# Rows of the last mixture: indirect stores and plain loads in place of plain stores and indirect loads

## What was changed

For the last mixture each tile's result is written by an indirect DMA from POOL (`pool_put`) straight to the places of its tokens in `ys`, which now has one row for each pair of token and choice, ahead of them one block of 128 rows that takes the tiles' unused rows. The destinations `DST` come from a third column block in the matmul that inverts the sorting (`r_inv`), and from three more VectorE operations. The post stage then reads each group with one plain DMA of 256 KB from SP (`sp_got`) into one of eight buffers `ROWS`, which lie where the weights `WX` were. The first mixture keeps plain stores and indirect gathers. The digits of all engines in the phase `last` are laid anew; those of phase `one` are extended for five more steps.

```diff
...
 NX = 4
 EARLY = (2, 3)
 LEFT = 5
+PUT = (2, 3)
+NU = 8
 T0 = tuple(sum(TLS[:k]) for k in range(len(TLS) + 1))
 WE_N = 512 + 4 + 128
...
-    def __init__(self, nc, name, dmas=1, slots=NS, ended=None):
-        old = ended.sems if ended else []
-        self.sems = old + [nc.alloc_semaphore(f"{name}{s}") for s in range(len(old), slots)]
+    def __init__(self, nc, name, dmas=1, slots=NS, ended=None, over=()):
+        old = [(sem, 16 * ended.dmas * NR) for sem in ended.sems] if ended else list(over)
+        self.sems = [sem for sem, _ in old] + [nc.alloc_semaphore(f"{name}{s}") for s in range(len(old), slots)]
         self.dmas, self.slots = dmas, slots
-        self.base = [16 * ended.dmas * NR for _ in old] + [0] * (slots - len(old)) if ended else [0] * slots
+        self.base = [n for _, n in old] + [0] * (slots - len(old))
     def inc(self, G):
         return self.sems[G % self.slots], 16
...
 class PlaceBufs:
-    def __init__(self, m, m2, ht, tiles):
+    def __init__(self, m, m2, ht, tiles, put):
         n = 2 * ht
         self.row = m("prow", 128 * n, BF16)[:, :].rearrange("p (j r) -> p j r", j=n)
         self.tile = m2("ptile", tiles * n, BF16)[:, 0:tiles * n].rearrange("p (j q) -> p j q", j=n)
-        self.id = m2("pid", 2 * tiles * n, BF16)[:, 0:2 * tiles * n].rearrange("p (j a q) -> p j a q", j=n, a=2)
+        self.a = 3 if put else 2
+        self.id = m2("pid", self.a * tiles * n, BF16)[:, 0:self.a * tiles * n].rearrange("p (j a q) -> p j a q", j=n, a=self.a)
 def build(nc, x, ctx, ctxk, itok, cst, col, row, wa, ws, wf, wf2, wx, wl, wl2, x1, ys, yf, pos, out):
...
         GK = [keep(f"GK{h}", 2 * most[h])[:, 0:2 * most[h]] for h in range(NH)]
         EID = [keep(f"EID{h}", 2 * most[h] + 7, I32)[:, 0:(2 * most[h] + 7)] for h in range(NH)]
         INV = [keep(f"INV{h}", 2 * most[h] + 7, I32)[:, 0:(2 * most[h] + 7)] for h in range(NH)]
+        DST = [keep(f"DST{h}", TLS[NH + h], I32)[:, 0:TLS[NH + h]] for h in range(NH)]
         r0 = keep.at
         RB = [RouteBufs(Area(nc, r0, 2688, f"k{k}"), HTS[k], TLS[k]) for k in range(2 * NH)]
         keep.at += 4 * 2688
...
         XB = [CrossBufs(Area(nc, a0 + s * size, AS, s)) for s in range(NS)]
         WX = nc.alloc_sbuf_tensor_at("WX", [128, 4096], F32, offset=a0)
         CF = nc.alloc_sbuf_tensor_at("CF", [128, 4096], F32, offset=a0 + 4 * 4096)
-        PB = [PlaceBufs(Area(nc, w0 - 4 * 4096, 4096, f"k{k}"), Area(nc, a0 + 4 * 4096, 4096, f"k{k}"), HTS[k], TLS[k]) for k in range(2 * NH)]
+        PB = [PlaceBufs(Area(nc, w0 - 4 * 4096, 4096, f"k{k}"), Area(nc, a0 + 4 * 4096, 4096, f"k{k}"), HTS[k], TLS[k], k in PUT) for k in range(2 * NH)]
         spare = Area(nc, w0 - 4 * 768, 768, "")
         PGb = spare("PGb", 4 * 32)[:, :].rearrange("p (j c) -> p j c", c=2)
         POSb = spare("POSb", 2 * 32, I32)[:, 0:2 * 32]
...
         MB = [MoeBufs(Area(nc, b0 + s * bsize, BS - VS - W, s), "e") for s in range(NS)]
         WB = [TileBufs(Area(nc, b0 + s * bsize, BS - VS - W, s), Area(nc, b0 + (s + 1) * bsize - 512 * NX, 128 * NX, s)) for s in range(NS)]
         GZ = [v3(Area(nc, b0 + s * bsize + 4 * (BS - VS - W), W, f"q{s}")("gz", W)[:, :], NT) for s in range(NS)]
+        ROWS = [WX[:, 512 * i:512 * i + 512].rearrange("p (t k d) -> p t k d", t=NT, k=2) for i in range(NU)]
         W2 = {"f": WX, "g": X1f}
         PSt = es.enter_context(nc.psum_tensor("PS", [128, 8, 512], F32))
...
         l_out = Load(nc, "out", NG)
         l_wt = Stream(nc, "l_wt", 1, 2 * NS, l_e)
         l_wx = Stream(nc, "l_wx", 1, NX * NS)
-        l_y = Stream(nc, "l_y", 1, 2 * NS)
+        l_y = Stream(nc, "l_y", 1, 2 * NS, over=[(l.sem, 16 * l.dmas) for l in (l_cst, l_wa0, l_wa1, l_ws, l_vec)] + [(ea.sem, 1)])
+        l_put = Stream(nc, "l_put", 1, 2 * NS)
         l_pgw, l_back = Load(nc, "pgw", NH), Load(nc, "back", 4 * NH)
         l_x1 = [Load(nc, f"x1_{k}", HTS[k] // NT) for k in range(NH)]
         l_gz = Stream(nc, "l_gz", 1, NS, l_ci)
+        l_rows = Stream(nc, "l_rows", 1, NU, over=[(l_y.sems[i], l_y.base[i] + 16 * len(range(i, T0[NH], NU))) for i in range(NU)])
...
                 for t in range(NT):
                     j = k0 + 2 * t + k
                     gk = GK[h][:, j:j + 1] if y == "g" else PGb[:, 2 * (NT * G + t) + k, 1:2]
-                    i = e.scalar_tensor_tensor(out=acc[:, t, :], in0=GOT[G % 2][:, t, k, :], scalar=gk, in1=acc[:, t, :], op0=ALU.mult, op1=ALU.add)
+                    rows = ROWS[G % NU] if y == "g" else GOT[G % 2]
+                    i = e.scalar_tensor_tensor(out=acc[:, t, :], in0=rows[:, t, k, :], scalar=gk, in1=acc[:, t, :], op0=ALU.mult, op1=ALU.add)
                 i.then_inc(*(sig.inc(G, "q_two", y) if k else o.inc()))
-        def pool_got(e, s, G, y):
-            h = half_with(G, y)
-            k0 = 2 * NT * (G - groups_of(h, y)[0])
-            last = 1 if y == "f" else 2 + h
-            if y == "f":
-                e.wait_ge(*bk.now())
-            for q in range(T0[last + 1] - 2 * NS, T0[last + 1]):
+        def pool_got(e, s, G):
+            e.wait_ge(*bk.now())
+            for q in range(T0[NH] - 2 * NS, T0[NH]):
                 e.wait_ge(*l_y.landed(q))
             if G >= 2:
-                e.wait_ge(*sig.at(G - 2, "q_two", y))
-            elif y == "g":
-                e.wait_ge(*sig.at(NG - 2 + G, "q_two", "f"))
+                e.wait_ge(*sig.at(G - 2, "q_two", "f"))
             for t in range(NT):
                 for k in range(2):
                     if t or k:
                         yield
-                    j = k0 + 2 * t + k
-                    rows, at = (ys[h], POS[h][:, j:j + 1]) if y == "g" else (yf, POSb[:, 2 * (NT * G + t) + k:2 * (NT * G + t) + k + 1])
-                    e.indirect_dma_start(out=GOT[G % 2][:, t, k, :], out_offset=None, in_=rows,
-                                         in_offset=bass.IndirectOffsetOnAxis(ap=at, axis=0)).then_inc(*l_got.inc(G))
+                    j = 2 * (NT * G + t) + k
+                    e.indirect_dma_start(out=GOT[G % 2][:, t, k, :], out_offset=None, in_=yf,
+                                         in_offset=bass.IndirectOffsetOnAxis(ap=POSb[:, j:j + 1], axis=0)).then_inc(*l_got.inc(G))
...
         def dve_post1(e, s, G):
             yield
-            e.wait_ge(*l_got.landed(NG + G))
+            e.wait_ge(*l_rows.landed(G))
             dve_two(e, G, xi(G), "g")
             yield
-        def pool_post1(e, s, G):
-            yield
-            yield from pool_got(e, s, G, "g")
-            yield
...
             k = NH * "fg".index(y) + half
             e.wait_ge(*sig.at(k, "r_ids"))
             for j in range(2 * HTS[k]):
-                i = e.matmul(ps(0, 1)[:, 0:2 * TLS[k]], PB[k].row[:, j, :], PB[k].id[:, j, :, :].rearrange("p a q -> p (a q)"), j == 0, j == 2 * HTS[k] - 1)
+                i = e.matmul(ps(0, 1)[:, 0:PB[k].a * TLS[k]], PB[k].row[:, j, :], PB[k].id[:, j, :, :].rearrange("p a q -> p (a q)"), j == 0, j == 2 * HTS[k] - 1)
             i.then_inc(*sig.inc(k, "r_inv"))
             yield
             e.wait_ge(*sig.at(k, "r_tok"))
...
             e.tensor_scalar(P.id[:, :, 0, :], P.tile, c("part"), None, ALU.mult)
             tv = "p (t k) q -> p t k q"
             e.tensor_tensor(P.id[:, :, 1, :].rearrange(tv, k=2), P.tile.rearrange(tv, k=2), bc(bc(c("iota", 0, HT), 2, 2), 3, TILES),
-                            ALU.mult).then_inc(*sig.inc(k, "r_ids"))
+                            ALU.mult).then_inc(*(o.inc() if k in PUT else sig.inc(k, "r_ids")))
+            if k in PUT:
+                e.tensor_tensor(P.id[:, :, 2, :], P.tile, bc(c("iota", 1, 2 * HT + 1), 2, TILES), ALU.mult).then_inc(*sig.inc(k, "r_ids"))
             yield
             e.wait_ge(*sig.at(k, "r_e2"))
             e.tensor_scalar(R.m, R.e2, 1.0, None, ALU.add).then_inc(*o.inc())
...
             e.wait_ge(*sig.at(k, "r_inv"))
             e.tensor_copy(R.idf, ps(0, 1)[:, 0:TILES]).then_inc(*o.inc())
             e.wait_ge(*o.now())
+            if k in PUT:
+                to, none = R.ge[:, 0:TILES], R.ge[:, TILES:2 * TILES]
+                e.scalar_tensor_tensor(out=to, in0=ps(0, 1)[:, 2 * TILES:3 * TILES], scalar=128.0, in1=R.idf, op0=ALU.mult, op1=ALU.add)
+                e.scalar_tensor_tensor(out=none, in0=ps(0, 1)[:, 2 * TILES:3 * TILES], scalar=0.0, in1=c("iota", 0, TILES), op0=ALU.is_equal, op1=ALU.mult).then_inc(*o.inc())
+                e.wait_ge(*o.now())
+                e.tensor_tensor(DST[half], to, none, ALU.add)
             e.scalar_tensor_tensor(out=inv, in0=ps(0, 1)[:, TILES:2 * TILES], scalar=128.0, in1=R.idf, op0=ALU.mult, op1=ALU.add).then_inc(*sig.inc(k, "r_tok"))
             yield
...
+        def pool_put(e, s):
+            yield
+            for n_, q in enumerate(tiles_of(s, "g")):
+                half, i = part(q) - NH, q - T0[part(q)]
+                e.wait_ge(*sig.at(part(q), "r_tok"))
+                e.wait_ge(*sig.at(q, "t_y"))
```

(97 more changed lines are left out.)

24 lines of the change are left out of this document (removed).

## The computation

```python
def _L1_ffn_ref(x, Wg, W1, b1, W2, b2):
    xs = x.reshape(-1, x.shape[-1])                     # 4096 x 128
    gate_logits = xs @ Wg                               # 8 experts
    weights, sel = jax.lax.top_k(gate_logits, TOP_K)    # TOP_K = 2
    weights = jax.nn.softmax(weights, axis=1)
    h = jax.nn.relu(jnp.einsum('td,edf->etf', xs, W1) + b1[:, None, :])
    out_e = jnp.einsum('etf,efd->etd', h, W2) + b2[:, None, :]
    picked = out_e[sel, tok[:, None]]
    return jnp.einsum('tk,tkd->td', weights, picked)
x = x + _L1_ffn_ref(_layernorm(x), ...)
```

## The kernel as it stood

| | before |
|---|---|
| median of 3 runs | 2206.26 us |
| the profiled execution's span | 2203.8 us |
| TensorE busy | 1897.0 us (86%) |
| VectorE busy | 1541.1 us (70%) |
| ScalarE busy | 1220.5 us (55%) |
| POOL (GpSimd) busy | 931.4 us (42%) |
| chain of waits, share of the span | PE 60%, DVE 16%, ACT 9%, issue 7%, POOL 5%, DMA 2% |

### Profiler output for the unedited kernel

The page is one execution under the profiler, slowest core; times in us unless marked ns, Lnnn a source line. Parts: engine busy times, 40 slices in busy tenths (PEclk is TensorE's granted clock), DMA queues, the critical chain, the costliest instruction groups (busy, mean ns, idle before and its releaser), DMA issues.

```text
span 2203.8 us, 67984 instructions
## 1 busy us (share of the span) xinstructions
PE 1897.0 (86%) x27216; PEld 1567.8 (71%) x27216; DVE 1541.1 (70%) x4317; ACT 1220.5 (55%) x2841; POOL 931.4 (42%) x1140
## 2 busy tenths in 40 slices
PE   6788898999988998899979778869499999999992
PEld 4666676767767777677757567768378888889981
DVE  7478688787887878789757656575597665864332
ACT  6346775577755686557856344434354554444551
POOL 2542336423354333543244535235574222226466
PEclk9999999999999999999999789979799999999996
DMA  4000000000000000000010032787210000107884
GB/s 148 6 6 2 1 2 6 6 1 2 2 6 5 2 2 2 6 6 2 2 40 7 15 79 60 213 167 219 88 37 20 7 7 4 47 23 191 229 226 119
DMA packets 98343, 110.72 MB, mean 50 GB/s; under 512 B 32048, under 2 KB 72496, under 8 KB 97520
## 3 DMA queue, kind: packets, MB, share of 16 engines
q1 hardware_dynamic: 88944, 87.73, 14.4%
q0 software_dynamic: 9088, 18.63, 3.5%
HBM read 89.73 MB, written 16.58 MB: 48 GB/s over the span
## 4 chain that ended last, share of the span: by engine, by line
PE 60%; DVE 16%; ACT 9%; issue 7%; POOL 5%; DMA 2%; POOLq 0%; SPq 0%; DVEq 0%; ACTq 0%
PE PS L2171 6%; PE PS L2150 5%; PE PS L1614 4%; PE PS L701 4%; PE PS L1620 4%; PE PS L1087 4%; POOL GOT L1772 3%; PE PS L1102 2%; PE PS L1076 2%; PE PS L1063 2%; PE PS L1187 2%; DVE mx L1081 2%; PE PS L1094 2%; PE PS L1204 2%; PE PS L1198 2%
## 5 line engine op out<-in xcount | busy, mean ns | idle before, releaser
L2185 ACT ACTIVATE wh<-PS,we 128x128 f32<-128x128 f32 x624 | 172.8, 382 | 188.8 <-PE PS L2150 188.2
L2039 POOL DMA_INDIRECT wx<-x,INV x156 | 151.9, 974 | 195.1 <-PE PS L2162 93.5
L1081 DVE TENSOR_REDUCE mx<-PS 128x8 f32<-128x512 f32 x256 | 174.9, 683 | 65.4 <-PE PS L1076 37.9
L667 POOL TENSOR_TENSOR xrs<-xrs,Cs 128x2 f32<-128x2 f32 x112 | 79.7, 712 | 323.9 <-DVE xrs L659 323.1
L1083 DVE TENSOR_TENSOR P<-PS,mx 128x512 f32<-128x512 f32 x256 | 176.9, 691 | 8.8
L2150 PE MATMUL PS<-wxT,we 128*128 128x128 f32 x1248 | 167.4, 280 | 12.2 <-issue 12.2
L1087 PE MATMUL PS<-Cs,P 128*128 128x128 f32 x1024 | 159.0, 288 | 19.9 <-ACT P L1509 13.9
L1650 ACT ACTIVATE eh<-PS 128x256 f32<-128x256 f32 x256 | 93.5, 384 | 131.1 <-PE PS L1614 129.6
L2150 PEld LDWEIGHTS PS<-wxT,we 128*128 128x128 f32 x1248 | 154.4, 195 | 15.7 <-issue 15.5
L1087 PEld LDWEIGHTS PS<-Cs,P 128*128 128x128 f32 x1024 | 119.7, 146 | 50.3 <-ACT P L1509 22.6
L1614 PE MATMUL PS<-exF,WX 128*128 128x256 f32 x512 | 149.7, 393 | 3.8 <-DVE X L1670 3.5
(11 more groups left out here) (357 smaller groups left out, 5103.8 us busy)
## 6 DMA issues: line engine op xcount, KB each, us to landing
we<-in_wf SPq DMA_DIRECT2D x78, 322.0 KB, 3.8
we<-in_wl SPq DMA_DIRECT2D x78, 322.0 KB, 3.8
yf<-wy SPq DMA_DIRECT2D x78, 64.0 KB
ys<-wy SPq DMA_DIRECT2D x78, 64.0 KB
R<-in_wa SPq DMA_DIRECT2D x1, 3072.0 KB, 14.7
wx<-x,INV POOLq DMA_INDIRECT x156, 4.1
X<-in_x SPq DMA_DIRECT2D x4, 512.0 KB, 14.9
WX<-in_wf SPq DMA_DIRECT2D x1, 2048.0 KB, 7.7
```

The costliest lines, as they stand in the source:

```text
L1081: e.tensor_reduce(A.mx[r], S3, AX, ALU.max).then_inc(*o.inc())
L2039: e.indirect_dma_start(out=WB[s].x[q // NS % NX], out_offset=None, in_=x1[k], in_offset=bass.IndirectOffsetOnAxis(ap=INV[k % NH][:, q - T0 ...
L2185: i = e.activation(B.h[:, 128 * f:128 * f + 128], ps(s, 1)[:, 128 * f:128 * f + 128], ACT.Relu, bias=w[:, 512 + f:513 + f])
```

## A guess before measuring

POOL's issue was taken to bound the last mixture: 140 indirect DMAs at 1.26 us, last put near 2171. The shorter tail gave about 2184 with POOL ahead, about 2193 with its delay; routing added 1 to 2: 2194 us, range 2183 to 2208.

## On the chip

The kernel now needs 0.98% more time.

The kernel became slower: 2226.3 us (2223.83 to 2227.59, 4 runs) against 2204.55 us (2202.49 to 2207.6, 4 runs), a ratio of 1.0098 with a 95% interval of 1.0083 to 1.0112. The profiled execution's span grew from 2203.8 to 2225.4 us, by 21.6. The two traces give three marks by which it can be divided: the start of the last matmul of the last attention (`PS<-Vn,P`), and the starts of the first and the last bias addition `wy` of the last mixture.

The account below looks back on a forecast made before the run.

Parts of the forecast that it names:

- The tail shrinks from 42 us to about 22: After the last result at 2161.8: put 1.3 + 4.1 us, six plain loads, add 1.3, closing 4.2; end about 2184.
- The sum: End of the kernel: about 2184 with POOL ahead; about 2193 with the last put issued near 2171 instead of 2163.
- TensorE sets the pace at 2.0 us a tile, POOL now needs 2 x 1.26 = 2.5 us: Last mixture: a tile's fetch and put take POOL longer than TensorE; fetches 16 tiles ahead hide only 20 us.
- From about 1995 POOL issues 140 DMAs without a stop: Last mixture: 62 fetches and 78 puts at 1.26 us fill 176 us; last put near 2171 instead of 2163.
- puts as work that POOL can do at any time: Last mixture: the sum has 78 puts beside the tiles at 1.26 us each; waits appear only on the slower side.
- The larger routing costs 1 to 2 us: Routing's chain: a third column block in the inversion and three small VectorE operations add 1 to 2 us.
- The new orders move some microseconds either way: Engines' fixed orders: laying them anew may gain or lose some microseconds.
- The way to the slower side: Last mixture: puts waiting in POOL's order hold back fetches, TensorE starves; some 20 us longer, near 2214; slower 0.12.

## Afterwards

### Why the prediction was wrong

The prediction was 2194 us, faster; measured were 2226.3, slower by 1.0%. The tail gave 25.5 us back, and more was lost ahead of it. The main cause is in the mixture: from its first to its last result it took 201.6 us instead of 172.0. Two causes of this are shown, and each is enough by itself: the 78 indirect puts on POOL, and the new orders of the engines (the fixed sequence in which each engine takes the steps of all streams). The runs, in which only the way of storing and the set of orders differ:

| | plain stores | puts |
|---|---|---|
| all orders of before: time, first to last result | 2175.8 us, 170.2 us | 2212.1 us, 202.7 us |
| all orders of after: time, first to last result | 2231.3 us, 202.9 us | 2226.3 us, 201.6 us |

With plain stores the rows stay in tile order, so those two kernels only tell a price. Under the orders of before the puts cost 36 us (2212.1 against 2175.8; 32 by the ratios to the kernel before that ran beside them). Under the orders of after they cost nothing that shows. So for this stretch it doesn't help to take only the puts away, nor to put only the orders back. The second cause is the delay ahead of the mixture, 15.6 us, which the new orders alone bring. With puts the new orders cost 12 to 14 us in all (2226.3 against 2212.1, ratios 1.0098 and 1.0042), and the first result is 15.9 us later (2007.1 against 1991.2).

Step by step:

- *The tail shrinks from 42 us to about 22.* Right in kind, and better than forecast: 16.8 us. The sum counted five further loads at 1.1 to 1.5 us each behind the first. In fact all six loads were issued within 3.4 us, and VectorE waited for the first alone (4.7 us) and then added without a gap for 7.1 us.
- *TensorE sets the pace at 2.0 us a tile, POOL now needs 2 x 1.26 = 2.5 us.* Right that POOL would need more than TensorE, though the 2.0 us came from one stretch of 50 us; over the whole stretch the kernel before took 172.0 / 77 = 2.2 us a tile. The 201.6 us are 2.6 us a tile, which looks like POOL's pace (37 to 40 DMAs in 50 us), but is no proof of it: with plain stores under the same orders it is 202.9 us, while POOL issues 40 DMAs in 100 us.
- *From about 1995 POOL issues 140 DMAs without a stop, so the last put is issued near 2171 instead of 2163.* This is the step that failed. The stretch of the tiles was taken to grow by some 8 to 10 us; it grew by 29.6, and the last put was issued at 2209.7. First, POOL had more left: not 62 but all 78 fetches stood open at 1995 (the kernel before had 65), the first issued at 1995.0, since the attention ended late. 155 periods of 1.26 us from there end at 2190. Second, POOL did stop, for the 20 us from there to 2209.7; its waits for results come to 16.4 us. With puts and all orders of before it is the same: first fetch at 1980.9, last put at 2195.9, again 20 us and again 16.4 us of waits for results.
- *Behind that step: puts as work that POOL can do at any time.* A put waits for its result, and its result's buffer waits for it. With puts and all orders of before, VectorE waited 39.2 us for landings of puts, against 3.0 us for landings of plain stores without them. Pairing the n-th result with the n-th put in order of time, a put was issued 10.2 us (median) after its result began, a plain store 3.9 us; the put's landing adds 4.1. A stream's tile comes each 8 us at 2.0 us a tile and has two buffers, which leaves 16 us. And the tile's fetch stands in the same queue: there the last fetch was issued at 2180.1 and the last result began at 2193.9. A kernel with plain stores and 78 spare gathers in the puts' places, under the orders of before, took 2196.4 us: of the 32 us between the ratios 0.9895 and 1.0042 some 20 go with POOL's load and some 12.5 with the rest of the put. In the kernel after these waits are small: VectorE waited 2.8 us for landings of puts, TensorE 0.5 us for a fetch, and a put was issued 4.9 us (median) after its result began. There the orders themselves make TensorE as slow, and the chain of waits from 2025 to 2150 us holds no step of POOL.
- *The larger routing costs 1 to 2 us.* The size agrees, though no run changes the routing alone: from the last attention product to the first result it is 34.2 us before and 35.6 and 35.5 us in the two kernels with all orders of before.
- *The new orders move some microseconds either way.* This failed too: the sum has them at nothing, and they delay the end of the attention ahead of the mixture by 15.6 us (from 1955.3 to 1970.9); from 1700 to 1950 us TensorE idles 9.9 us instead of 1.7. With all orders of before that delay is gone, puts or not (the last attention product starts at 1955.6 and 1947.5). And within the mixture they alone cost as much as the puts: taking the puts off POOL under the new orders gained nothing, 2231.3 us, since TensorE's order then waits at the same places as with the puts. That they were laid to fit the pace of POOL is likely, but no run shows it.
- *The way to the slower side: fetches held back in POOL's fixed order, the mixture 20 us longer, 2214 us.* The direction came, and more than the length; the mechanism is only half shown. With puts and all orders of before POOL waited 16.4 us for results and the mixture took 32.5 us longer, but TensorE waited only 2.7 us for landings of fetches, against 11.3 us for VectorE's bias additions, the step that waits for landings of puts. In the kernel after TensorE didn't starve for fetches. Keeping only POOL's waits for results, without the puts, under the new orders could not be judged, as these hide such costs (2237.5 us against 2231.3, intervals that overlap).

Why POOL must bear this: the Trainium skill, DMA: Bandwidth & Descriptors, section "🔬 SWDGE vs HWDGE vs iDMA", says that DMAs issued from GpSimd have their descriptors computed by software on its cores, while SP's are made by hardware. The trace agrees as far as it goes: a 64 KB indirect DMA keeps POOL for 1.26 us, a plain store of the same size keeps SP for 0.43 us; as one is indirect and the other plain, this doesn't compare the engines alone.

### What to carry to other kernels

Moving work off the tail onto an engine beside the critical one is free only while that engine's whole time for one unit, gaps between its instructions included, stays under the unit's time on the bottleneck; here 1.26 us became 2.5 against 2.0 to 2.2. A store that passes through that engine also holds its buffer for the engine's queue, so count result to put to landing against the time until the buffer's next use. And where every engine runs a fixed order, compare two data paths under one whole set of orders, and better under both sets: here the puts cost 36 us under one and nothing under the other, and halves of two sets were slower than either.

### What the runs showed of the hardware

- POOL with nothing but indirect DMAs of 64 KB is full at a busy share of 0.76: 0.95 to 0.98 us each and 0.30 us between them, 40 in 50 us, whether it gathers or puts.
- Landing took a median of 3.6 us for a put and 3.9 us for a gather of 64 KB in the kernel after, and 4.1 and 3.5 us in the one with puts and all orders of before; neither direction was the slower one in both.
- TensorE's granted clock was low in the stretch where it idled most: with puts and all orders of before it was busy 35.1 of 50 us from 2100 to 2150 and the clock's mean was 0.83, a mix of its two levels 1.2 and 2.4 GHz; with plain stores it was busy 47.8 of 50 and held 1.00. It made 252 matmuls in the 35.1 us and 411 in the 47.8, 139 against 116 ns of busy time each, so a starved TensorE loses a little twice. The busy share of a stretch alone doesn't tell the clock: at 40.9 of 50 us it held 1.00 with puts, at 40.4 it was 0.90 with the spare gathers.
